# A routed feed-forward layer: fp32 experts, wide gathered rows, and all shared tiles first

### Which function is being tuned?

```python
def ffn(x, sw1, sw2, sw3, ew1, ew2, ew3, wr):          # hidden width H = 341
    shared = silu(x @ sw1.T) * (x @ sw3.T) @ sw2.T
    top_p, top_i = top_k(softmax(x @ wr.T), 2)
    gates = sum(one_hot(top_i, 8) * (top_p / sum(top_p))[..., None], axis=-2)
    u, v = einsum('bsd,ehd->bseh', x, ew1), einsum('bsd,ehd->bseh', x, ew3)
    eo = einsum('bseh,edh->bsed', silu(u) * v, ew2)
    return shared + einsum('bsed,bse->bsd', eo, gates)
...
h = layernorm(x) * (1 + cb) + sb
x = x + gb * ffn(h, ...)
```

### Which lines change?

The experts' matmuls take fp32 operands directly, one matmul where three were. The weights are loaded straight to their places. A row in DRAM holds the normed row, gb of its batch and the two gates, and the gather brings all of it (2,056 bytes instead of 1,024); VectorE scales a sorted tile's result with both before it is sent. There are 5 row buffers instead of 3. All 16 shared tiles run ahead of the 39 sorted ones, and the end only adds.

```diff
-EARLY = 12
+EARLY = NBLK
+ROWBUFS = 5
+RW = 2 * E + TOPK
...
-    h2_rows = nc.dram_tensor("h2_rows", (TOK, E), f32).ap()
+    h2_rows = nc.dram_tensor("h2_rows", (TOK, RW), f32).ap()
...
# SyncE: w_shared at the start, the rest behind attention, on one queue with the rows of shared tiles
+            def weights(e):
+                mine = weights_of(e)
+                for t in range(e * HID // P, (e * HID + HID - 1) // P + 1):
+                    first, last = max(e * HID, t * P), min(e * HID + HID, t * P + P)
+                    sp.dma_start(mine[:, 0:UPC].rearrange("p (s n) -> p s n", n=HID)[:, :, first - e * HID:last - e * HID],
+                                 wff[t, :, 0:2 * KT * P].rearrange("p (s n) -> p s n", n=P)
+                                 [:, :, first - t * P:last - t * P], allow_slow_non_contiguous=last - first == 1
+                                 ).then_inc(w_in[e], 16)
...
+            sp.wait_ge(normed, GROUPS)
+            for e in range(NEXP, 0, -1):
+                weights(e)
+            sp.wait_ge(lg_mm, B)
+            for i in range(EARLY - 3):
+                shared_rows(i)
...
+            for b in range(B):
                 for k in range(TOPK):
-                    sp.dma_start(y_in[d % 2][:, k, :, :], y_rows.rearrange("(k n p) e -> k p n e", k=TOPK, p=P)
-                                 [k, :, 2 * d:2 * d + 2, :]).then_inc(y_back[d % 2], 16)
+                    sp.dma_start(y_in[:, k, b * NB:(b + 1) * NB, :], y_rows[k * TOK + b * T:k * TOK + (b + 1) * T, :]
+                                 .rearrange("(n p) e -> p n e", p=P)).then_inc(y_back[b], 16)
...
# GpSimd
             def fetch(i):
                 j = i - EARLY
-                pool.wait_ge(rows_t, i - 2)
-                pool.indirect_dma_start(out=rows[i % 3][:, :], out_offset=None, in_=h2_rows,
+                if shared_block(i - ROWBUFS) is None:
+                    pool.wait_ge(y_scaled, i - ROWBUFS + 1)
+                else:
+                    pool.wait_ge(rows_t, i - ROWBUFS + 1)
+                pool.indirect_dma_start(out=rows[:, i % ROWBUFS, :], out_offset=None, in_=h2_rows,
...
             def send(i):
                 j = i - EARLY
-                pool.wait_ge(y_kept, j + 1)
+                pool.wait_ge(y_scaled, i + 1)
...
-            for i in range(EARLY - 6, EARLY + NTILE):
-                if i + 6 < EARLY + NTILE:
-                    fetch(i + 6)
+            for i in range(EARLY - ROWBUFS, TILES):
+                if i < EARLY:
+                    fetch(i + ROWBUFS)
                 if shared_block(i) is not None:
-                    if i < EARLY:
-                        add_shared(i)
+                    add_shared(i)
                 else:
                     send(i)
+                    if i + ROWBUFS < EARLY + NTILE:
+                        fetch(i + ROWBUFS)
...
# TensorE, up projection
                 for kt in range(KT):
-                    at = (side * KT + kt) * HIDP
-                    mm(o, hi[:, kt, :], base(0, at, HIDP, P), kt == 0, False)
-                    mm(o, hi[:, kt, :], base(1, at, HIDP, P), False, False)
-                if side == 0:
-                    pe.wait_ge(hT_lo_done, i + 1)
-                for kt in range(KT):
-                    at = (side * KT + kt) * HIDP
-                    last = mm(o, lo[:, kt, :], base(0, at, HIDP, P), False, kt == KT - 1)
+                    last = mm(bank(n, slice(0, HID)), hT2[i % 2][:, kt, :], base((side * KT + kt) * HID, HID, P),
+                              kt == 0, kt == KT - 1)
...
# VectorE, a sorted tile
+                if blk is None:
+                    mine = rows[:, i % ROWBUFS, :]
+                    own.link(dve.tensor_tensor(gsel[:, :], mine[:, 2 * E:RW], pick[:, i - EARLY, :], ALU.mult))
+                    own.link(dve.tensor_reduce(gate[:, :], gsel[:, :], AX.X, ALU.add))
                 dve.wait_ge(y_mm, i + 1)
...
+                if blk is None:
+                    dve.scalar_tensor_tensor(y_sb[i % 3][:, :], bank(4, slice(0, E)), gate[:, 0:1], mine[:, E:2 * E],
+                                             ALU.mult, ALU.mult).then_inc(y_scaled, 1)
```

More of the change, by code:

```diff
@@ L46 @@
 COLSECS = [SEC_SA, SEC_CA]
[L49 to L52, removed]
 RING = ["S0", "S1", "S2", "S3", "MT", "S4", "S5", "S6", "S7", "S8", "S9", "OT"]
@@ L120, in build @@
         rstd = sb("rstd", [P, NB], f32)
-        w_raw = [sb(f"w_raw{i}", [P, NHC * E], f32) for i in range(2)]
         lg = sb("lg", [P, NB, NEXP], f32)
@@ L140, in build @@
         pad_f = sb("pad_f", [P, NTILE], f32)
+        to_f = sb("to_f", [P, NTILE], f32)
+        pick = sb("pick", [P, NTILE, TOPK], f32)
+        gsel = sb("gsel", [P, TOPK], f32)
+        gate = sb("gate", [P, 1], f32)
         to_row = sb("to_row", [P, NTILE], i32)
@@ L164, in build @@
         place.close()
-        y_in = [sb(f"y_in{i}", [P, TOPK, 2, E], f32) for i in range(2)]
-        ffn = ctx.enter_context(ExitStack())
[L168 to L175, removed]
+        sb("small_space", [P, NBLK * (P // 2 + NTILE)], f32)
+        turned = ctx.enter_context(ExitStack())
+        rows = sb("rows", [P, ROWBUFS, RW], f32, turned)
+        hT2 = [sb(f"hT2{i}", [P, KT, P], f32, turned) for i in range(2)]
+        sil = sb("sil", [P, HID], f32, turned)
+        hh = sb("hh", [P, HID], f32, turned)
+        turned.close()
+        turning = ctx.enter_context(ExitStack())
+        aT = [sb(f"aT{i}", [P, KT, T], f32, turning) for i in range(2)]
+        turning.close()
+        beginning = ctx.enter_context(ExitStack())
+        mod_sb = sb("mod_sb", [B, 4, E], f32, beginning)
+        mod_sg = sb("mod_sg", [B, 2, E], f32, beginning)
+        beginning.close()
+        sb("turned_space", [P, ROWBUFS * RW + 2 + 2 * KT * P + 2 * HID + 14], f32)
+        finishing = ctx.enter_context(ExitStack())
+        y_in = sb("y_in", [P, TOPK, NBLK, E], f32, finishing)
+        finishing.close()
+        ffn = ctx.enter_context(ExitStack())
+        sb("second_norm_space", [P, 2 * B * E + 4 * B * E + 2 * NB * E + B * KT * E + 2 * KT * T + 1024], f32, ffn)
+        w_all = sb("w_all", [P, NEXP * WC], f32, ffn)
+        hid = sb("hid", [P, NHC, P], f32, ffn)
         y_sb = [sb(f"y_sb{i}", [P, E], f32, ffn) for i in range(3)]
@@ L195, in build @@
         wo_ga = sb("wo_ga", [P, B, KT, E], f32, early)
-        aT = [sb(f"aT{i}", [P, KT, T], f32, early) for i in range(2)]
+        during = early.enter_context(ExitStack())
+        max_T = [sb(f"max_T{i}", [NPART * GM, T], bf16, during) for i in range(2)]
+        mx = sb("mx", [P, NB, GM], f32, during)
+        mx_rest = sb("mx_rest", [P, NB, GM], f32, during)
+        mx_part = sb("mx_part", [P, NB, NPART, GM], bf16, during)
+        rsum = sb("rsum", [P, NB, 2, 2], f32, during)
+        o_w = sb("o_w", [P, NB, 2, 2, VD], f32, during)
+        o_d = sb("o_d", [P, NB, 2, VD], f32, during)
+        o_sq = sb("o_sq", [P, NB, 2, VD], f32, during)
+        o_ss = sb("o_ss", [P, NB, 2], f32, during)
+        during.close()
         late = early.enter_context(ExitStack())
@@ L203, in build @@
         probs = [sb("probs0", [P, 10, T], f32, early)]
[L204 to L212, removed]
         once = early.enter_context(ExitStack())
@@ L247, in build @@
         wo_ready, at_t, aT_ready, wo_mm, o_read = (sem(n) for n in ("wo_ready", "at_t", "aT_ready", "wo_mm", "o_read"))
-        xn2_ready, xn2_T, h2_ready, h2_kept = (sem(n) for n in ("xn2_ready", "xn2_T", "h2_ready", "h2_kept"))
+        xn2_ready, xn2_T, h2_ready = (sem(n) for n in ("xn2_ready", "xn2_T", "h2_ready"))
+        h2_kept = [sem(f"h2_kept{b}") for b in range(B)]
+        gb_kept, gates_kept = sem("gb_kept"), sem("gates_kept")
         lg_mm, lg_read, lg_sub, lg_exp, routed = (sem(n) for n in ("lg_mm", "lg_read", "lg_sub", "lg_exp", "routed"))
@@ L251, in build @@
             "placed_mm", "at_ready", "found_mm", "found_read", "rows_known", "own_known"))
[L252 to L256, removed]
+        w_in = [sem(f"w_in{i}") for i in range(EXPERTS)]
+        row_in = [sem(f"row_in{i}") for i in range(ROWBUFS)]
+        row_got = [sem(f"row_got{i}") for i in range(ROWBUFS)]
+        rows_t, hT2_done = sem("rows_t"), sem("hT2_done")
         u_mm, v3_mm, sil_done, hh_done, hh_t = (sem(n) for n in ("u_mm", "v3_mm", "sil_done", "hh_done", "hh_t"))
-        hid_hi_done, hid_lo_done, y_mm = sem("hid_hi_done"), sem("hid_lo_done"), sem("y_mm")
-        y_scaled, y_added, y_kept = sem("y_scaled"), sem("y_added"), sem("y_kept")
+        hid_done, y_mm = sem("hid_done"), sem("y_mm")
+        y_scaled, y_added, out_ready, out_sent = (sem(n) for n in ("y_scaled", "y_added", "out_ready", "out_sent"))
         y_sent = [sem(f"y_sent{i}") for i in range(3)]
-        y_back = [sem(f"y_back{i}") for i in range(2)]
-        first_done, both_done, gated, out_ready, out_sent = (sem(n) for n in (
-            "first_done", "both_done", "gated", "out_ready", "out_sent"))
+        y_back = [sem(f"y_back{b}") for b in range(B)]
```

(178 more changed lines are left out.)

129 lines of the change are left out of this document (43 added, 86 removed).

### What does the profiler show before the change?

The page is one execution under the profiler, slowest core; times in us unless marked ns, Lnnn a source line. Parts: engine busy times, 40 slices in busy tenths (PEclk is TensorE's granted clock), DMA queues, the critical chain, the costliest instruction groups (busy, mean ns, idle before and its releaser), DMA issues.

```text
span 739.4 us, 13195 instructions
## 1 busy us (share of the span) xinstructions
PE 597.9 (81%) x4510; PEld 416.1 (56%) x4510; DVE 465.4 (63%) x1001; ACT 361.5 (49%) x686; POOL 334.3 (45%) x472
## 2 busy tenths in 40 slices
PE   2793799999999999999987646663899999999400
PEld 2451344545545454554545536563899999999300
DVE  5651858888888888888866667264444433443521
ACT  0442157777777777777771213433334444444210
POOL 6201015555555555555574332456465555552321
PEclk9996669999999999999999765877799999999855
DMA  8043331111111111111010333434222222221343
GB/s 271 1 137 134 100 123 50 51 51 51 51 51 51 50 52 50 50 51 51 26 35 1 114 109 107 124 119 130 75 60 78 71 68 68 79 67 43 100 128 113
DMA packets 39039, 58.05 MB, mean 78 GB/s; under 512 B 4828, under 2 KB 27227, under 8 KB 38976
## 3 DMA queue, kind: packets, MB, share of 16 engines
q1 hardware_dynamic: 33824, 45.51, 19.6%
q0 software_dynamic: 3744, 9.31, 4.2%
q10 hardware_dynamic: 1408, 2.39, 0.9%
HBM read 43.67 MB, written 14.04 MB: 78 GB/s over the span
## 4 chain that ended last, share of the span: by engine, by line
PE 63%; DVE 12%; DMA 9%; POOL 4%; ACT 4%; SPq 3%; issue 3%; POOLq 0%; DVEq 0%; ACTq 0%
PE ps L911 39%; PE ps L962 11%; DVE mx L1332 5%; DMA w_raw<-wff_in 4%; POOL w_all L511 3%; PE ps L904 3%; PE ps L1152 2%; DMA y_in<-y_rows 2%; PE ps L968 2%; DMA k_parts<-qk_part 1%; PE ps L935 1%; PE ps L1122 1%; DVE xn L1251 1%; SPq L337 1%; ACT w_all L678 1%
## 5 line engine op out<-in xcount | busy, mean ns | idle before, releaser
L686 ACT ACTIVATE probs<-ps 128x512 f32<-128x512 f32 x320 | 185.8, 595 | 76.7 <-PE ps L911 67.2
L1332 DVE TENSOR_REDUCE mx<-ps 128x4 f32<-128x512 f32 (+2 forms) x192 | 192.2, 1041 | 32.5 <-PE ps L911 32.5
L911 PE MATMUL ps<-q_x,k_x 75*128 75x384 bf16 (+3 forms) x512 | 119.3, 307 | 1.1 <-ACT probs L686 0.7
L911 PE MATMUL ps<-k_x,q_x 72*128 72x384 bf16 (+3 forms) x512 | 106.5, 311 | 3.4 <-DVE mx L1332 1.1
L962 PE MATMUL ps<-probs,v_all 128*32 128x512 f32 (+3 forms) x1024 | 89.3, 445 | 0.0
L536 POOL TENSOR_TENSOR o_ss<-o_ss,minus_half 128x8 f32<-128x8 f32 x32 | 52.5, 1641 | 79.8 <-DVE o_ss L1370 79.8
L1517 DVE TENSOR_TENSOR hT_lo<-ps,hT_hi 128x256 fp32r<-128x256 f32 x55 | 23.4, 425 | 88.8 <-ACT hT_hi L766 88.8
L530 POOL TENSOR_SCALAR_AFFINE_SELECT probs<-probs 128x512 f32<-128x512 f32 x128 | 78.8, 625 | 0.0
L511 POOL TENSOR_TENSOR w_all<-w_raw,w_all 128x512 fp32r<-128x512 f32 (+15 forms) x37 | 44.2, 1204 | 70.4 <-ACT w_all L678 70.4
L911 PEld LDWEIGHTS ps<-k_x,q_x 72*128 72x128 bf16 x512 | 40.5, 100 | 44.2 <-issue 15.6
L911 PE MATMUL ps<-w_all,hT_hi 128*128 x312 | 64.9, 330 | 0.0
(11 more groups left out here) (180 smaller groups left out, 1044.8 us busy)
## 6 DMA issues: line engine op xcount, KB each, us to landing
q_x<-q_parts SPq DMA_DIRECT2D x32, 288.0 KB
w_raw<-wff_in SPq DMA_DIRECT2D x32, 256.0 KB
k_x<-k_parts SPq DMA_DIRECT2D x32, 144.0 KB
y_in<-y_rows SPq DMA_DIRECT2D x16, 256.0 KB, 3.0
q_parts<-qk_part SPq DMA_DIRECT2D x24, 128.0 KB
x_sb<-x_in SPq DMA_DIRECT2D x4, 512.0 KB, 7.2
h_rows<-xn SPq DMA_DIRECT2D x4, 512.0 KB, 3.9
rows<-h_rows SPq DMA_DIRECT2D x16, 128.0 KB, 2.5
```

Source lines behind the costliest of these rows:

```text
L686: act.activation(probs[par][:, k, :], bank(ring(f"S{k}")), ACT.Exp).then_inc(exp_done, 1)
L911: return pe.matmul(o, lhsT, rhs, start=start, stop=stop, skip_group_check=True)
L1332: return dve.tensor_reduce(mx[:, n, c], src, AX.X, ALU.max).then_inc(max_done, 1)
```

### How long did it take before?

| what | before |
|---|---|
| time, median of 3 runs | 747.09 us (741.76 to 747.6) |
| profiled execution, its own time | 741.2 us |
| its span | 739.4 us |
| TensorE's mean granted clock over the span (1.00 is 2.4 GHz) | 0.894 |
| first transpose for a shared tile | 451.8 us |
| one sorted tile, from its first matmul to the next tile's | 3.51 us |
| gather of 128 rows of 1 KB, issue to landing, median | 2.8 us |
| last matmul ends | 692 us |

### Did it help?

New time over old: 0.970, so faster.

The changed kernel takes 723.47 us (median of 4 runs, 720.68 to 724.98) against 746.4 us (median of 4 runs, one more than in the table of before): ratio 0.970, 95% interval 0.9646 to 0.9754. It is faster by 3%, where 10% was forecast.

The account below looks back on a forecast made before the run. The gather loop was taken to bind the sorted tiles: first sorted tile at 496 us, 39 x 3.6 = 140 plus 5 to drain gives 641, about 30 for the end gives 671; forecast 674 us, range 638 to 702.

Parts of the forecast that it names:

- An fp32 matmul costs 0.43 us for 512 columns: Experts' matmuls on TensorE: at this price, and 0.109 us for 128 columns, a tile needs 2.3 us instead of 3.5.
- First sorted tile near 496 us: Start of the sorted stage: norm and router shorter, then 16 shared tiles at 2.4 to 3 us; 496 against 535.
- The term for norm and router: Stage between attention and the shared tiles: taken as some 6 us shorter.
- Attention was taken as untouched: Stage ahead of the experts: the forecast named limits only behind attention and gave no term for a change in attention.
- The loop of scaling, sending, fetching and gathering allows 3.5 us a sorted tile and binds: Sorted stage: the loop's steps take 7.0 us for two tiles, 3.5 each, the old period; 3.6 was used for 39 tiles.
- TensorE idles a third of the sorted stage, and its clock may fall: Sorted stage: idle TensorE may lose clock, so 3.6 us a tile; at 1.2 GHz 4.6 us a tile, +39 us.
- The end 30 us instead of 48, as seven round trips go: After the sorted tiles: eight loads of y issued together replace seven round trips of 6 us; about 30 us instead of 48.

### Why was the prediction wrong?

The forecast was 674 us (638 to 702); the kernel took 723.5. The direction was right, the size wrong by 50 us. The main cause of the measured gain is the end: all loads of y, the experts' results, are issued together. Before, they came in eight pieces through two buffers, and from the third on each was loaded only when earlier ones had been worked off: six round trips of 5.9 us behind the last matmul. From the last matmul to the end of the program it takes 23.9 us instead of 47.4. With the loads put back one after another the changed kernel took 745.1 us, the time before; the kernel before with only its loads issued together took 720.6 us. All else in the change adds 7 us in the traces: attention 12.2 longer, the stage of norm and router 5.6 shorter, the tiles 0.7 longer.

- **"An fp32 matmul costs 0.43 us for 512 columns", so a tile needs 2.3 us of TensorE: this step failed.** The row read was a projection of keys with four records of 512 columns in 1.72 us. The program has two matmuls there (one for each half of the features); the trace lists each fp32 matmul as two records. One matmul of 512 columns takes 0.86 us, 4.0 cycles a column at 2.4 GHz, and one of 341 columns 0.575 us. A tile is 2.30 + 1.30 + 0.55 = 4.15 us, more than the 3.51 of three fp32r matmuls, which take 0.165 us each for 342 columns (twelve in 1.98 us). The transposes, also fp32, are one record each and were read rightly. The Trainium skill, page "FP8 and Floating Point Precision", section "TensorE Precision Notes", says that true FP32 takes 4 passes through the array; the 4.0 cycles a column in the traces agree. With three fp32r matmuls for each fp32 one and all else as changed, the kernel took 702.0 us, 21.5 less. It isn't the whole 35 us that the fp32 matmuls cost (worked out below), as TensorE then waits for gathered rows.
- **First sorted tile near 496 us: its first up projection came at 531** (537.5 in the kernel before, by the same mark). Some 12 us are attention's delay, the other 23 the 16 shared tiles, 72.9 us long instead of about 50. The term for norm and router was right: 5.6 us shorter, 6 forecast. The experts' weights, 8.4 MB in short pieces on SyncE's queue, delayed no matmul: TensorE never waits for them.
- **Attention was taken as untouched: it ended 12.2 us later.** The diff has SyncE wait for gb and store it between two of attention's load steps. That was in the change and not in the sum. With these stores moved behind attention's loads the kernel took 711.1 us, 12.4 less.
- **The loop of scaling, sending, fetching and gathering allows 3.5 us a sorted tile and binds: it wasn't the limit, and its sum carried the wrong price too.** The forecast put 0.9 us for transposes and down projection in the loop; the changed kernel takes 1.78, which makes the loop 3.9 us a tile (an estimate from its rows). With one fp32r matmul for each product this part is 0.93, TensorE waited 38.9 us for gathered rows, and a sorted tile took 3.53 us on average; so the steps of the loop and its other terms were about right. The gather of 2,056-byte rows landed in 3.4 us (3.3 assumed). Since TensorE needs 4.15 us, the sorted tiles took 168 us from first to last matmul, not 145.
- **TensorE idles a third of the sorted stage, and its clock may fall: it didn't.** It was busy 98% between 550 and 650 us at a granted clock of 1.00 (2.4 GHz). In the kernel with one product it was busy 63% there and the clock was 0.86, so the worry fits a kernel that waits.
- **The end 30 us instead of 48, as seven round trips go: right in kind, 23.9 against 47.4.** There were six such trips behind the last matmul; the first two pieces were loaded under the last shared tiles. Left out was that the old order hid the landing of the last results and the loads of y under four shared tiles. With the old order alone put back the changed kernel took 713.0 us, 10.5 less.

So the tiles took 240.9 us, as 240.2 before: 55 x 0.64 = 35 us more of matmuls, against 34 us less of waiting (240.2 - 55 x 3.51 = 47 before, 240.9 - 55 x 4.15 = 13 after; waiting here includes work at the low clock and the pipeline's ends). That the matmul form was the loss is shown. What gave the 34 us back is shown only in part: with three fp32r matmuls and the rest as changed, a tile has as many matmuls as before, and the tiles took 218.3 us against 240.2. Before, TensorE waited 16.4 us for rows that ScalarE rounds and 10.5 for the sorted positions, and its granted clock was 0.75 over the 86 us up to the first sorted tile; in the changed kernel these are 0.5 us, 2.6 us, and 0.95 over 73 us. That the removed split of the weights is behind this fits, but it was not tried alone.

The miss adds up: 35 us at the first sorted tile, 23 in the sorted stage, 6 less at the end give 52, against 723.2 - 671 = 52 of the span.

### What carries over to other kernels?

Before a row is used as a price, divide its time by the matmuls that the program issues there, not by its records: fp32 matmuls show as two records, and their cost is the sum. Read a diff for every wait and issue that it puts on a queue that another stage also uses; here a wait for gb and four stores in front of attention's loads cost 12.4 us, more than half of what the new end gave. And when a large change brings little, time its stages apart: here one part, worth 23 us, was to be had alone.

### What did the runs show of the hardware that was not expected?

- Per column at 2.4 GHz, fp32 took 4.0 cycles (two records of 2.0; an fp32 transpose is one record) and fp32r 1.2. Three fp32r products are therefore cheaper than one fp32 matmul: 3 x 0.165 = 0.50 us against 0.575 for about 341 columns.
- Doubling the bytes of a gathered row, from 1,024 to 2,056, moved the gather of 128 rows from 2.8 to 3.4 us from issue to landing (medians; 3.3 had been assumed).
- Between a result being ready and the start of GpSimd's indirect DMA that sends it, 0.8 us pass, as the forecast had read from the kernel before: in the changed kernel y is scaled at 601.06 us (600.58 + 0.48) and the send starts at 601.87.
